# Expert blocks of 256 choices in place of 384, with two sets of output accumulators, in an audio tower with a mixture of experts

## The edit

`J`, the number of 128-slot parts of a block, goes from 3 to 2, so `TB` from 384 to 256, and `NB` becomes (32640 + 8 * 255) // 256 = 135. Each block has 2 gathers and 2 scatters, 4 transposes, 30 hidden matmuls of 256 columns and 12 output pairs of unchanged shape. `ps_y` becomes two sets of two banks, so that the outputs of block b wait for VectorE's reading of block b - 2 in place of b - 1; in all PSUM holds `ps_xT` in one bank, `ps_hid` in three and `ps_y` in four. The fill of the slot table, now of 161 blocks, is done in two DMAs, since it exceeds 128 partitions. Semaphore counts follow `J`.

```diff
--- before.py
+++ after.py
@@ -29,11 +29,12 @@
 S = SPG * NP
 C = int(2 * 1.25 * S / E)
 TPG = 2 * SPG
-J = 3
+J = 2
 TB = 128 * J
 PER_EXPERT = -(-G * C // TB)
 ECAP = PER_EXPERT * TB
 BLOCKS_ALL = E * PER_EXPERT + 1
+HALF_ALL = -(-BLOCKS_ALL // 2)
 NB = (2 * G * S + E * (TB - 1)) // TB
 FT = F // 128
 DW = 256
@@ -123,8 +124,8 @@
     vm_full = sb("vm_full", [32, DZ])
     vm_hi = sb("vm_hi", [32, DZ], F32R)
     vm_lo = sb("vm_lo", [32, DZ])
-    pads = sb("pads", [BLOCKS_ALL, TB, 2])
-    padids = sb("padids", [BLOCKS_ALL, TB], I32)
+    pads = sb("pads", [HALF_ALL, TB, 2])
+    padids = sb("padids", [HALF_ALL, TB], I32)
     zeros = sb("zeros", [128, J * DW])
     half = sb("half", [128, 2])

@@ -281,8 +282,9 @@
                 ffn.load(sp, e)
             if t == 1:
                 sp.wait_ge(pads_set, 3)
-                sp.dma_start(routing.tab_dram.rearrange("(b r) w -> b (r w)", r=TB), pads[:].rearrange("b r w -> b (r w)")) \
-                    .then_inc(filled, 16)
+                slots = routing.tab_dram.rearrange("(b r) w -> b (r w)", r=TB)
+                for first, count in ((0, HALF_ALL), (HALF_ALL, BLOCKS_ALL - HALF_ALL)):
+                    sp.dma_start(slots[first:first + count], pads[0:count].rearrange("b r w -> b (r w)")).then_inc(filled, 16)
                 sp.dma_start(xs_dram[B * 256:B * 256 + TB].rearrange("(p j) d -> p (j d)", j=J), zeros[:]).then_inc(filled, 16)
                 sp.dma_start(out[B * 256:B * 256 + TB].rearrange("(p j) d -> p (j d)", j=J), zeros[:, 0:J * D]) \
                     .then_inc(filled, 16)
@@ -299,7 +301,7 @@
             sp.wait_ge(h2_stored[i], 16 * len(range(i, B, 3)))
         for i in range(2):
             sp.wait_ge(x_stored[i], 32 * (B // 2))
-        sp.wait_ge(filled, 48)
+        sp.wait_ge(filled, 64)

     @block.gpsimd
     def _(pool):
@@ -329,7 +331,7 @@
             sending = [(g, t - (SPG * g + 11)) for g in range(G) if 0 <= t - (SPG * g + 11) < 4]
             for g, quarter in sending:
                 if g == 0 and quarter == 0:
-                    pool.wait_ge(filled, 48)
+                    pool.wait_ge(filled, 64)
                 routing.dispatch(pool, g, range(4 * quarter, 4 * quarter + 2))
             if t < B:
                 n = t
@@ -1094,9 +1096,9 @@
     wout = sb("wout", [128, 2, FT, 2, D], F32R)
     yrow = sb("yrow", [128, 2, J, D])

-    ps_x = psum("ps_xT", [128, 2, 512])
+    ps_x = psum("ps_xT", [128, 2, TB])
     ps_h = psum("ps_hid", [128, 3, 512])
-    ps_y = psum("ps_y", [128, J, 512])
+    ps_y = psum("ps_y", [128, 2, J, 512])

     tab_in = [sem(f"table_in_{i}") for i in range(4)]
     x_in = [sem(f"xrow_in_{i}") for i in range(3)]
@@ -1128,7 +1130,7 @@
             row = sp.value_load(lists.row[0:1, b:b + 1], min_val=0, max_val=E * ECAP)
             if b >= 4:
                 rest(b - 2)
-                sp.wait_ge(added, 48 * (b - 3))
+                sp.wait_ge(added, 16 * J * (b - 3))
                 sp.wait_ge(y_ready, b - 3)
             sp.dma_start(tab[:, b % 4, :, :].rearrange("p j w -> p (j w)"),
                          tab_dram[bass.ds(row, TB), :].rearrange("(p j) w -> p (j w)", j=J)).then_inc(tab_in[b % 4], 16)
@@ -1154,12 +1156,12 @@
             if b + 2 < NB:
                 gather(b + 2)
             pool.wait_ge(y_ready, b + 1)
-            wait(pool, added, 48 * b)
+            wait(pool, added, 16 * J * b)
             for j in range(J):
                 pool.indirect_dma_start(out, bass.IndirectOffsetOnAxis(ap=tab[:, b % 4, j, 0:1].bitcast(I32), axis=0),
                                         yrow[:, b % 2, j, :], None, bounds_check=B * 256 + TB - 1, oob_is_err=True,
                                         compute_op=ALU.add).then_inc(added, 16)
-        pool.wait_ge(added, 48 * NB)
+        pool.wait_ge(added, 16 * J * NB)

     @block.scalar
     def _(act):
@@ -1191,10 +1193,10 @@
                 high_wi(b + 1)
                 high_x(b + 1)
                 high_wo(b + 1)
-            wait(act, added, 48 * (b - 1))
+            wait(act, added, 16 * J * (b - 1))
             for j in range(J):
                 act.wait_ge(y_mm, J * b + j + 1)
-                act.activation(yrow[:, b % 2, j, :], ps_y[:, j, 0:D], ACT.Copy, scale=tab[:, b % 4, j, 1:2]).then_inc(y_half, 1)
+                act.activation(yrow[:, b % 2, j, :], ps_y[:, b % 2, j, 0:D], ACT.Copy, scale=tab[:, b % 4, j, 1:2]).then_inc(y_half, 1)

     @block.vector
     def _(dve):
@@ -1229,7 +1231,7 @@
                 low_wo(b + 1)
             for j in range(J):
                 dve.wait_ge(y_half, J * b + j + 1)
-                ins = dve.scalar_tensor_tensor(yrow[:, b % 2, j, :], ps_y[:, j, D:2 * D], tab[:, b % 4, j, 1:2],
+                ins = dve.scalar_tensor_tensor(yrow[:, b % 2, j, :], ps_y[:, b % 2, j, D:2 * D], tab[:, b % 4, j, 1:2],
                                                yrow[:, b % 2, j, :], ALU.mult, ALU.add)
             ins.then_inc(y_ready, 1)

@@ -1238,7 +1240,7 @@
         PASSES = ((0, 0), (0, 1), (1, 0))

         def transpose_x(b):
-            pe.wait_ge(x_in[b % 3], 48 * (b // 3 + 1))
+            pe.wait_ge(x_in[b % 3], 16 * J * (b // 3 + 1))
             wait(pe, x_lo, b)
             for j in range(J):
                 for part in range(2):
@@ -1262,15 +1264,15 @@
             if b + 1 < NB:
                 transpose_x(b + 1)
             pe.wait_ge(wo_lo, b + 1)
-            wait(pe, y_ready, b)
+            wait(pe, y_ready, b - 1)
             for j in range(J):
                 for f in range(FT):
                     if j == 0:
                         pe.wait_ge(h_lo, FT * b + f + 1)
                     slots_f = [part[:, f, j * 128:(j + 1) * 128] for part in hid]
-                    pe.matmul(ps_y[:, j, 0:2 * D], slots_f[0], wout[:, b % 2, f, :, :].rearrange("p h d -> p (h d)"),
+                    pe.matmul(ps_y[:, b % 2, j, 0:2 * D], slots_f[0], wout[:, b % 2, f, :, :].rearrange("p h d -> p (h d)"),
                               start=(f == 0), stop=False)
-                    ins = pe.matmul(ps_y[:, j, D:2 * D], slots_f[1], wout[:, b % 2, f, 0, :],
+                    ins = pe.matmul(ps_y[:, b % 2, j, D:2 * D], slots_f[1], wout[:, b % 2, f, 0, :],
                                     start=False, stop=(f == FT - 1))
                 ins.then_inc(y_mm, 1)

```

## What the kernel has to compute

```python
# x: (64, 1, 16384) -> 255 patches of 128 samples, hop 64, in each of 64 rows
def tok(x, W1, W2, b2):                      # tokens of 192
    h = jnp.einsum('bpd,kd->bpk', patches, W1)
    return jnp.einsum('bpk,ek->bpe', h, W2) + b2
def attn(x, memory, Wq, bq, Wk, bk, Wv, bv, Wo, bo):   # one head, 8 memory tokens appended
    cat = jnp.concatenate([x, jnp.broadcast_to(memory[None], (b, m, d))], axis=1)
    q, k, v = cat @ Wq + bq, cat @ Wk + bk, cat @ Wv + bv
    att = jax.nn.softmax(jnp.einsum('bqd,bkd->bqk', q, k) * d ** -0.5, axis=-1) * row_mask
    return (jnp.einsum('bqk,bkd->bqd', att, v) @ Wo + bo)[:, :n, :]
def ffn(x, w_router, wi, wo):                # 8 experts, top 2, 16 groups of S = 1020 tokens
    C = int(2 * 1.25 * S / 8)                # 318 places of an expert in a group
    probs = jax.nn.softmax(jnp.einsum('gsd,de->gse', xg, w_router), axis=-1)
    gate, idx = jax.lax.top_k(probs, 2)
    # place of a choice = its rank among its expert's choices; those past C are dropped
    expert_in = jnp.einsum('gsec,gsd->egcd', dispatch, xg)
    h = jax.nn.relu(jnp.einsum('egcd,edf->egcf', expert_in, wi))       # wi: (8, 192, 768)
    expert_out = jnp.einsum('egcf,efd->egcd', h, wo)                   # wo: (8, 768, 192)
    return jnp.einsum('gsec,egcd->gsd', combine, expert_out)
h = tok(x, W1, W2, b2)
h = h + attn(layernorm(h), memory, ...)
h = h + ffn(layernorm(h), w_router, wi, wo)
```

## Where the time went without the edit

| | |
|---|---|
| time, median of 3 runs | 1749.0 us (1745.75 to 1757.91) |
| time of the profiled execution | 1738.79 us |
| its span | 1736.8 us |
| PE busy (matmuls) | 1513.9 us, 87% |
| PEld busy (weight loads) | 1467.3 us, 84% |
| DVE (VectorE) busy | 1104.2 us, 64% |
| ACT (ScalarE) busy | 982.1 us, 57% |
| POOL (GpSimd) busy | 1217.2 us, 70% |

### One profiled run, no edit

One profiled execution on the slowest core, in us unless ns is written; L12 is line 12 of the kernel. 1 busy time (PEld: TensorE's weight loads), 2 busy tenths in 40 slices (PEclk: granted clock), 3 DMA queues, 4 the chain that ended last, 5 costly groups with the idle time before them and its releaser, 6 DMA issues.

```text
span 1736.8 us, 31625 instructions
## 1 busy us (share of the span) xinstructions
PE 1513.9 (87%) x9498; PEld 1467.3 (84%) x9498; DVE 1104.2 (64%) x3123; ACT 982.1 (57%) x2195; POOL 1217.2 (70%) x1105
## 2 busy tenths in 40 slices
PE   5887787877787750699999999999999999999997
PEld 4877777776777640699999999999999999999997
DVE  3566666656666651466666666666666666666664
ACT  1665665655565540466666666666666666666664
POOL 1226666665666666488888888888888887888885
PEclk8998998999998975799999999999999999999999
DMA  2234444333223320344454554444444444454453
GB/s 64 67 107 124 97 96 96 92 70 69 56 62 64 68 62 1 81 100 99 93 99 100 101 101 98 101 100 100 101 100 100 101 101 99 99 102 98 97 99 56
DMA packets 171945, 152.95 MB, mean 88 GB/s; under 512 B 56722, under 2 KB 148753, under 8 KB 171778
## 3 DMA queue, kind: packets, MB, share of 16 engines
q0 software_dynamic: 61184, 63.62, 23.2%
q1 hardware_dynamic: 110594, 87.34, 18.0%
HBM read 56.90 MB, written 57.79 MB: 66 GB/s over the span
## 4 chain that ended last, share of the span: by engine, by line
PE 59%; issue 0%; DMA 0%; POOL 0%; SPq 0%; DVE 0%; ACT 0%; POOLq 0%
PE ps_hid L1260 28%; PE ps_y L1271 19%; PE ps_y L1273 8%; PE ps_xT L1245 4%; POOL out L1159 0%; DMA xrow<-normalized_tokens,tab 0%; DMA tab<-slot_table 0%; SPq L1128 0%; SPq L1125 0%; DVE xmain_lo L1203 0%; SPq L1133 0%; ACT xmain_hi L1168 0%; DVE xrest_lo L1204 0%; SPq L1123 0%; ACT yrow L1197 0%
## 5 line engine op out<-in xcount | busy, mean ns | idle before, releaser
L1159 POOL DMA_INDIRECT out<-yrow,tab x276 | 435.7, 1579 | 125.5 <-issue 102.0
L1271 PE MATMUL ps_y<-wout,hid_hi 128*128 128x384 f32 x1656 | 483.4, 362 | 0.0
L1147 POOL DMA_INDIRECT xrow<-normalized_tokens,tab x276 | 386.6, 1401 | 95.6 <-issue 69.0
L1224 DVE SCALAR_TENSOR_TENSOR hid_lo<-ps_hid,hid_hi 128x384 fp32r<-128x384 f32 x552 | 307.8, 558 | 198.5 <-ACT hid_hi L1189 198.5
L1273 PE MATMUL ps_y<-wout,hid_lo 128*128 128x192 f32 x1656 | 414.6, 250 | 0.0
L1189 ACT ACTIVATE hid_hi<-ps_hid 128x384 fp32r<-128x384 f32 x552 | 271.7, 492 | 222.5 <-PE ps_hid L1260 222.5
L1273 PEld LDWEIGHTS ps_y<-wout,hid_lo 128*128 128x128 f32 x1656 | 316.4, 191 | 0.0
L961 POOL DMA_INDIRECT slot_table<-entry,idx x256 | 263.6, 1030 | 70.5 <-issue 70.2
L1271 PEld LDWEIGHTS ps_y<-wout,hid_hi 128*128 128x128 f32 x1656 | 311.1, 188 | 0.0
L1197 ACT ACTIVATE yrow<-ps_y,tab 128x192 f32<-128x192 f32 x276 | 116.5, 422 | 160.3 <-PE ps_y L1273 159.1
L1260 PE MATMUL ps_hid<-xmain_hi,wmain_hi 128*128 128x384 f32 x552 | 187.8, 340 | 2.1 <-DVE xrest_lo L1204 2.1
(11 more groups left out here) (253 smaller groups left out, 2963.1 us busy)
## 6 DMA issues: line engine op xcount, KB each, us to landing
wrest<-wi_rest_all SPq DMA_DIRECT2D x92, 384.0 KB, 3.0
out<-h SPq DMA_DIRECT2D x64, 192.0 KB
normalized_tokens<-xn SPq DMA_DIRECT2D x64, 192.0 KB
p<-in_x SPq DMA_DIRECT2D x127, 64.0 KB, 3.8
wo_all<-in_L_ffn_wo SPq DMA_DIRECT2D x8, 576.0 KB
xrow<-normalized_tokens,tab POOLq DMA_INDIRECT x276, 3.3
out<-yrow,tab POOLq DMA_INDIRECT x276
normalized_tokens<-xn SPq DMA_DIRECT2D x64, 64.0 KB
```

Of the source, the lines that this page charges most:

```text
L1147: pool.indirect_dma_start(xrow[:, b % 3, j, :], None, xs_dram, bass.IndirectOffsetOnAxis(ap=tab[:, b % 4, j, 0:1].bitcast(I32), axis=0), b ...
L1159: pool.indirect_dma_start(out, bass.IndirectOffsetOnAxis(ap=tab[:, b % 4, j, 0:1].bitcast(I32), axis=0), yrow[:, b % 2, j, :], None, bound ...
L1224: dve.scalar_tensor_tensor(hid[1][:, f, :], ps_h[:, f % 3, 0:TB], 0.0, hid[0][:, f, :].bitcast(F32), ALU.max, ALU.subtract).then_inc(h_lo, 1)
L1271: pe.matmul(ps_y[:, j, 0:2 * D], slots_f[0], wout[:, b % 2, f, :, :].rearrange("p h d -> p (h d)"), start=(f == 0), stop=False)
```

## Timing with the edit

New time over old: 1.0249, so slower.

| | before | after |
|---|---|---|
| time, median | 1749.89 us (1745.75 to 1757.91, 4 runs) | 1791.92 us (1788.28 to 1805.91, 4 runs) |
| ratio to before | | 1.0249 (95% interval 1.0183 to 1.0315) |
| time of the profiled execution | 1738.79 us | 1790.77 us |
| its span | 1736.8 us | 1789.1 us |
| PE busy | 1513.9 us, 87% | 1543.2 us, 86% |

The change makes the kernel 2.5% slower, some 42 us.

The account below looks back on a forecast made before the run. TensorE was taken to set the expert stage's pace: 1013 us for 92 blocks, 1010 for 135. Terms of -3, -2 and +10 us made it a few microseconds slower: 1756 us, range 1735 to 1795.

Parts of the forecast that it names:

- the stall at the hidden banks: Expert stage, three hidden banks: product, delay and both passes take 1.75 of 1.82 us, costing 0.05 to 0.1 us a block.
- TensorE's own work would cancel: Expert stage: 92 blocks of 11.0 us make 1013 us, 135 blocks of 7.48 us make 1010 us.
- The second set of output banks is worth nothing: Output banks in PSUM: the second set removes a wait that TensorE does not have, so it gains nothing.
- The single passes: Hidden tile with 256 choices: ScalarE's pass about 0.38 us (0.492 before), VectorE's about 0.42 us (0.558 before).
- GpSimd takes 6.6 us a block, below 7.5: Expert stage: GpSimd's two gathers and two scatters with issue gaps take 6.6 us a block, below the block's 7.5.
- The strongest way to a clear loss: Hidden matmuls: bank chain or weight load lags, 0.13 us instead of 0.121; 0.3 us a block, 36 us, about 1790 us.
- The first stage was taken as unchanged: Stage ahead of the expert stage: no line of the prediction counted it.
- Head and tail of the expert stage: Start and end of the expert stage: they lose one gather and one scatter, about 3 us.
- The block lists: The block lists grow by about 1.5 us.

## Review

### Why the prediction was wrong in its point and held in its range

Forecast were 1756 us (the terms named add up to 1754) with a range of 1735 to 1795, most likely within 1% of before; measured were 1791.9, 2.5% slower (interval 1.8 to 3.2%). The time lies in the range, 36 us above the point, and a loss of over 1% had been given 0.38. The range held because it was wide enough for a larger stall and not because the terms were right: one of them, the stall at the hidden banks, was put at 7 to 14 us and measured 35, and another, the first stage, was not counted.

**The main cause.** Blocks of 256 shorten TensorE's work per block from 11.0 to 7.44 us, but ScalarE's and VectorE's weight conversions stay as they were, once a block. The loop from the last hidden tile through these conversions and the outputs to the first hidden tile of the next block now takes 7.67 us, so that tile's bank is free too late: the fourth hidden tile, which needs it, starts 0.278 us behind its predecessor in place of 0.12, its second product comes 0.10 us late as well, and a block takes 7.75 us. The expert stage becomes 31.5 us longer (1030.7 to 1062.2 us in the profiles); about 10 of the 42 us of loss lie in the first stage (below). Shown from two sides: with five hidden banks in place of three the stall at the fourth tile went and the stage was 13 us shorter than with three (1047.6 against 1060.7), and with five sixths of one VectorE conversion left out and the banks as they were, TensorE's wait for VectorE's part of the hidden tiles fell from 20.7 to 0.6 us between 820 and 1700 us and the stage was 23 us shorter (1037.5).

**TensorE's own work would cancel.** Right. A product of 256 columns starts every 0.12 us (forecast 0.121), and the shortest blocks took 7.43 to 7.44 us (forecast 7.48): 135 x 7.44 = 1004 us against 92 x 11.01 = 1013. The weight load behind such a product keeps up: the loads start 0.12 us apart as well, while the record of each lasts 0.19 us, so they overlap. The Trainium skill, "TensorE: Matmul & The Clock Gate", section "LDWEIGHTS (loading the stationary operand)", puts a load of 128 columns at 128 / 1.2 = 107 ns, an estimate by which it hides behind a product of 120 ns but not behind one of 80; by that, the trace agrees: the products of 256 columns follow each other without a gap in the loads.

**The second set of output banks is worth nothing.** Right. With one set of two banks in its place a block took 7.75 us and the ratio was 1.0220 (1.0189 to 1.0251), that of the change 1.0249 (1.0183 to 1.0315).

**A stall of 0.05 to 0.1 us a block at the hidden banks.** Right place, wrong size. The step was: product, ScalarE's pass and VectorE's pass of a hidden tile take 1.75 us of the 1.82 that three bank turns last, so that 7 to 14 us in all may be lost. Measured were 0.26 us a block at this place, 35 us, and blocks 0.3 us longer than TensorE's own work. The single passes were sized well (0.384 and 0.422 us for 0.38 and 0.42). The terms named (0.61 for the product, a delay of 0.25, and the passes) add up to 1.66 and not 1.75; with part of VectorE's conversion left out the chain took 1.72 us of 1.81 and the stall that stayed was 0.06 us a block. So the chain by itself costs what was forecast. The step that failed is that it was counted as if VectorE were free at the start of a block. It is not: it works without a gap from the weights to the outputs, 3.5 us, and reaches the first hidden tile 0.6 us after ScalarE began on it. A sum of busy times looked comfortable (6.3 of 7.5 us were estimated for VectorE, 6.0 of 7.75 measured); the path through both engines, with 0.25 us before ScalarE's conversion and 0.13 us between the engines, is not in it.

**GpSimd takes 6.6 us a block, below 7.5.** Wrong, and in the arithmetic: the prediction's own terms, 2 x (1.58 + 1.40 + 0.66), give 7.3, not 6.6. Measured were 7.73 us in a block of the changed kernel, gaps included, with gathers at 1.53 us on the mean: that fills the block, though the busy share is 81%. It is not the first limit: with one of two gathers left out a block still took 7.73 us, and with part of VectorE's conversion left out and both gathers in place half of the gathers took under 1.06 us, so their length gives way. But its tokens are the second, 0.1 us behind the first: with five hidden banks TensorE waited for gathered tokens and a block took 7.66 us. With five banks and one gather less it took 7.57 us and the kernel was 0.7% slower than before (interval 0.5 to 1.0%); what was left of the stage's loss, 7.9 us, goes by the rows with a third wait, of the first hidden tile for the conversions, which ScalarE starts late. Why it does stays open.

**The strongest way to a clear loss.** It gave 1790 us, if the chain over the three banks or the weight load behind a product did not keep up and each hidden product took 0.13 us in place of 0.121. The three banks were the place, but not in this way: the products stay at 0.12 us, and one bank turn a block is late. The weight load kept up. That the time came out within 2 us of 1790 is partly luck, since it counts nothing for the first stage.

**The first stage was taken as unchanged.** Wrong. It became about 10 us longer (707.9 against 698.2 us on one chip, in a kernel with blocks of 256 and one with blocks of 384), a quarter of the loss, with loads of patches that come up to 7.9 us late once the scatters into the slot table have begun (1.5 us before the change). The size is rough, since profiles of the same first stage on one chip lie up to 10 us apart. With 21 in place of 20 places for blocks of an expert, which sets the experts' regions 43,008 bytes apart as before the change and not 40,960, the first stage was 16.6 us shorter than in a kernel with 20 places measured beside it, the median time 13 us, and the ratio to before 1.0171. The fill in two DMAs (0.9994 in the kernel before), the sizes of the DRAM tensors (1.0238) and the SBUF addresses (1.0278) were tried alone and did not make it. So the distance is the cause as far as these runs tell, found by leaving the others out; how it slows the DMAs was not measured. The Trainium skill, "DMA: Bandwidth & Descriptors", section "Latency and other measured facts", reports that row pitches at large powers of two halve the rate of copies and that a few KiB of padding restore it; no run here has such pitches, and 40,960 bytes are not a power of two. Here 2 KiB more went with the shorter stage; whether it is the same effect is not shown.

**Small terms.** Head and tail of the expert stage were to lose about 3 us, and did: beyond its blocks the stage has 1030.7 - 92 x 11.01 = 17.8 us before and 1062.2 - 135 x 7.76 = 14.6 after. The block lists were to cost 1.5 us more. On VectorE they grew from 6.7 to 8.7 us, but cost no time: they end 29 us before the last scatter into the slot table before the change and 27 after it.

### What to carry to other kernels

Before a block is made smaller, divide what is done once a block on each engine by the new, shorter block, and then follow the one path that crosses engines around the block's boundary: an engine with 77% of busy time, as VectorE here, can be late by its order of work alone. Count an engine's gaps with its work: GpSimd was busy 81% of the time and its gathers, scatters and the gaps between them filled the block. When one wait is removed, look what is 0.1 us behind it: here blocks took 7.75 us, then 7.66 and 7.57, over a floor of 7.44. And where a size also sets distances in DRAM, compare the stages that the change does not touch.

### What the runs showed of the hardware

- Products of 256 columns in float32r start every 0.12 us at a granted clock of 1.00 (2.4 GHz), those of 384 columns every 0.173: 128 columns are 0.053 us, and 0.013 us a product are left over in both.
- A page on which PE is busy at 99.7% (299.15 of 300 us between 820 and 1120 us) can hold 0.3 us of waiting in a block of 7.75: the distance of starts shows it, the busy share does not.
- With regions of scattered 8-byte entries 40,960 bytes apart iteration 13 of the first stage took 15 to 17 us, and with regions 43,008 bytes apart 8.9 to 9.6, in eight profiles of the one and three of the other, without an exception.
- ScalarE's weight conversion, which starts behind a load of a register, began 0.15 us after a pass of 0.49 us before the change, and 0.26 us after one of 0.38 (medians): 0.64 us from the start of the pass in both, as if a shorter pass hid less of that load. That is not the whole of it: with five hidden banks the pass was as long and the conversion began 0.44 us after it.
- On GpSimd a gather of 128 rows took 1.0 to 2.2 us, a scatter with addition 1.6 us, and between two of them 0.30 us passed, 0.56 ahead of the first scatter of a block: in the changed kernel these gaps are about a fifth of GpSimd's time.
